# One ring of five PSUM banks for scores and jobs, and one weighting less between scores 3 and 4

## The chip, the cores and the metric

One of the cores of a Trainium2 chip runs the kernel. The metric is the device time of one execution in microseconds. The rest of this text calls the engines TensorE (PE in the profile; PEld is its weight load), VectorE (DVE), ScalarE (ACT), GpSimd (POOL) and SyncE (SP, which here only issues DMAs).

## What is computed

Two cross-attention layers, one after the other, over 8 batches: 56 queries of 512 channels (32 heads of 16), 1500 context positions. Layer 0 projects queries, keys and values; layer 1 takes the context itself as keys and values.

```python
# layer 0
Q = x @ Wq.T + bq;  K = ctx @ Wk.T + bk;  V = ctx @ Wv.T + bv     # 32 heads of 16
attn = softmax(where(mask, Q K^T / 4, -inf))
x = layernorm(x + (attn V) @ Wo.T + bo)
# layer 1
z = layernorm(x)
out = x + softmax(where(mask, (z @ Wq1.T) ctx^T / 4, -inf)) ctx @ Wout.T
```

## The kernel before

Work goes in 64 **units** `(layer, ct, b)`: one layer, one quarter `ct` of the channels (8 heads), one batch. `PLAN` lists them in order and interleaves the two layers of neighbouring batches, so unit u = 22 is (0,1,3) and 19 is (1,3,1). A unit has 6 **groups** g of 250 positions. For each group TensorE makes two **score** tiles (L747: 16 matmuls, the two tiles in the two halves of the rows at once; four passes, which are high and low parts of queries and keys and, fourth, row maxima and mask), ScalarE takes their exponentials into one of four `probs` buffers each (L948), and TensorE **weights** the values with them (`weigh`, L768, 16 matmuls, into `pv_ps`). GpSimd adds up the exponentials (L1212), and `total` (`sum`, L783) finishes the sums. The maxima of the next unit are made ahead: six **max rounds** `R` a unit (L707, two matmuls into two banks of their own, `max_ps`), each followed by two maxima on VectorE (L989); then `turn` (L713) turns them to rows and VectorE writes `max_rows` (L1001).

Between these stand the **jobs**: projections `K` (L670, 12 matmuls, read by ScalarE at L885 and then VectorE, `key_lo`, L969) and `V` (L683, 12 matmuls, copied by ScalarE at L900), `Q`, `z`, `Q1`, `out` (L795, added to `resid` by VectorE at L1123), `sum` and `turn`.

The order is written out by hand. `AFTER[u][g]` holds the tokens that follow the scores of group g of unit u, and each engine walks the same list and takes what concerns it. `plain(one, two, three)` makes the usual unit: group 0 is `OPEN`, and the jobs of `one`, `two` and `three` stand in groups 1, 3 and 5; a group without jobs has a `"weigh"` instead, which weights all groups up to the one before. A group with jobs has none, so that two weightings follow the next score. `START` is the order before the first unit: six V, three K, then V and max rounds in turn.

PSUM has eight banks here: three for scores (`sc_ps`, tile n in bank n % 3, so that a pair of tiles waits for the exponential of tile n - 2), two for max rounds, one for `pv_ps`, and two for jobs (`job_ps`, in turn: `Banks.before` gives the job two places back, whose reader TensorE waits for in `take_bank`). All waits of one engine are in its own order, so what stands behind a waiting instruction waits too.

Of the kernel before, what the change touches and what calls it, by code (L numbers as in the profile page):

```python
# [28 lines left out]
P = 128  # L29
# [7 lines left out]
RG = 2  # L37
# [12 lines left out]
SC = 3  # L50
# [35 lines left out]
def plain(one=(), two=(), three=(), **at):  # L86

    groups = [list(OPEN)]
    for g in range(1, G):
        stint = {1: one, 3: two, 5: three}.get(g, ())  # L90
        groups.append((list(stint) or ["weigh"]) + ["R"] * (g < G - 1) + list(at.get(f"g{g}", ())))
    return groups
# [62 lines left out]
class Banks:  # L155
# [30 lines left out]
    def slot(self, key):  # L186
        return self.where[key] % 2
# [29 lines left out]
def cross_attention(nc, x, xT, ctx, ctxT, mask0, mask1, mask0T, mask1T,  # L217
# [4 lines left out]
    with stack:  # L222
# [423 lines left out]
        def _(pe):  # L646
            def take_bank(key):

                if (old := banks.before(key)) is not None:
                    pe.wait_ge(free[banks.reader(old)], banks.freed(old))  # L650
                return job_ps[banks.slot(key)]
# [63 lines left out]
            def score(u, g, passes):  # L715
# [3 lines left out]
                if passes[0] == 0 and n + RG > SC:  # L719
                    pe.wait_ge(s_exp, n + RG - SC)  # L720
# [13 lines left out]
                for jj in range(GJ):  # L734
                    j = g * GJ + jj
                    t = slice(j * TP, (j + 1) * TP)
                    products = ((hi[:, t], qh), (lo[:, t], qh), (hi[:, t], ql), (max_keys[:, t], qm))
                    for m in passes:
                        x, y = products[m]
                        if m == 2 and j == 0:  # L740
                            pe.wait_ge(s_blk, 2 * u + 2)
                        if m == 3 and j == 0:
                            for one, batch in MASKS_IN.get(u, ()):
                                pe.wait_ge(s_maskw[one], (batch + 1) * 16)
                            pe.wait_ge(s_free_dve, banks.freed(("turn", u)))
# [134 lines left out]
        def _(act):  # L880
            def key_hi_part(key):
# [3 lines left out]
                nc.scalar.activation(key_hi[:, ct % 2, c * CW:(c + 1) * CW], job_ps[banks.slot(key)][:, 0:CW],  # L885
# [8 lines left out]
            def value_tile(key):  # L894
# [5 lines left out]
                nc.scalar.activation(e_flat[0:TP, j * H:(j + 1) * H], job_ps[banks.slot(key)][0:TP, :],  # L900
                                     ACT.Copy).then_inc(s_free_act, 1)

            def copy_numer(u):
# [4 lines left out]
                for n in range(2):  # L908
                    t = slice(n * S, (n + 1) * S)
                    nc.scalar.activation(job_ps[banks.slot(key)][:, NUMER][:, t], pv_ps[:, t], ACT.Identity, scale=hsel[:, n:n + 1]).then_inc(s_numer, 1)  # L910
# [3 lines left out]
            for k in range(KT):  # L914
                act.wait_ge(s_job, banks.done(("Q", k)))
                nc.scalar.activation(q0_all[:, k, :], job_ps[banks.slot(("Q", k))][:, 0:B * S], ACT.Identity,
# [15 lines left out]
            for u in range(NU):  # L932
                for g in range(G):
                    for h in range(RG):
# [13 lines left out]
                        nc.scalar.activation(tile_of(n).rearrange("p j c -> p (j c)"), sc_ps[n % SC][0:TP, 0:W], ACT.Exp).then_inc(s_exp, 1)  # L948
# [13 lines left out]
        def _(dve):  # L962
            def key_lo_part(key):
# [5 lines left out]
                nc.vector.scalar_tensor_tensor(out=key_lo[:, ct % 2, t], in0=job_ps[banks.slot(key)][:, 0:CW],  # L969
# [25 lines left out]
            def set_rows(u):  # L995
# [4 lines left out]
                bank = job_ps[banks.slot(key)][:, 0:PW]  # L1000
# [3 lines left out]
            def divide(u, step):  # L1004

                layer, ct, b = UNITS[u]
                bank = job_ps[banks.slot(("sum", u))]
# [91 lines left out]
            def turn_z(b):  # L1099
                key = ("z", b)  # L1100
                dve.wait_ge(s_job, banks.done(key))
                bank = job_ps[banks.slot(key)][:, 0:KT * S].rearrange("p (k s) -> p k s", k=KT)
# [4 lines left out]
            def queries1(b):  # L1107
                key = ("Q1", b)
                dve.wait_ge(s_job, banks.done(key))
                bank = job_ps[banks.slot(key)][:, 0:KT * S].rearrange("p (k s) -> p k s", k=KT)  # L1110
# [5 lines left out]
            def projected(key, step):  # L1116
# [4 lines left out]
                for p in range(2):  # L1121
                    c = slice(p * H // 2, (p + 1) * H // 2)
                    add = nc.vector.tensor_tensor(resid[0:S, c], job_ps[banks.slot(key)][p * HALF:p * HALF + S, 0:H // 2], resid[0:S, c], ALU.add)  # L1123
# [152 lines left out]
```

## Time and profile before

| | us |
|---|---|
| three runs | 1486.14, 1489.32, 1490.82 |
| median | 1489.32 |
| profiled execution | 1486.52 |
| its span, first to last instruction | 1484.6 |
| TensorE busy in it | 1418.8 |
| VectorE, GpSimd, ScalarE busy | 880.3, 678.1, 588.2 |
| mean granted TensorE clock | 0.99 |

A profile is one execution. Matmuls are pipelined, so a row's length is longer than what one costs in a stream: the distance from one block's start to the next one's is the block's price. The granted clock is a share of full speed, 1.00 for 2.4 GHz and 0.50 for 1.2 GHz. Times in a timeline count from the start of the span.

### The profile page before, as it was taken

To read this page: it belongs to the slowest core of one execution; us is meant where nothing else is said; L and a number is where in the kernel's file an instruction comes from. 1 tells how busy PE (TensorE), PEld (TensorE's weight loads), DVE (VectorE), ACT (ScalarE), POOL (GpSimd) and SP (SyncE) were. 2 spreads that over 40 slices of the span, in tenths; PEclk is the share of its full clock that TensorE was granted. 3 is DMA by queue.
4 is the path that set the end of the run, shared out by engine and by line. 5 is a ranking of instruction groups with operands and counts; after the bars stand their busy time and mean duration, and the time that the engine had idled before them with its cause. 6 is when DMAs were issued, how large, how long until landed. Compare 5 with 4: busy or idle time off the path is not lost.

```text
span 1484.6 us, 42586 instructions
## 1 busy us (share of the span) xinstructions
PE 1418.8 (96%) x18048; PEld 1132.1 (76%) x18048; DVE 880.3 (59%) x2292; ACT 588.2 (40%) x1194; POOL 678.1 (46%) x662
## 2 busy tenths in 40 slices
PE   5998999999999999999999999999999999999897
PEld 3777777877887778877888778887788777887775
DVE  5156536686366654667546773567636676457673
ACT  2234423453344433445234443344434443344343
POOL 0325224662356533564345633466334563256575
PEclk9999999999999999999999999999999999999999
DMA  9654432344514553236623466133441445221420
GB/s 348 212 191 174 173 126 84 122 157 149 182 64 150 172 196 126 84 131 216 215 79 115 136 202 237 57 123 128 168 151 64 147 140 197 77 64 58 138 67 28
DMA packets 117289, 209.66 MB, mean 141 GB/s; under 512 B 9724, under 2 KB 90492, under 8 KB 116508
## 3 DMA queue, kind: packets, MB, share of 16 engines
q1 hardware_dynamic: 116988, 206.60, 40.5%
q8 instruction: 143, 2.34, 0.7%
q10 hardware_dynamic: 112, 0.34, 0.1%
q14 instruction: 46, 0.38, 0.1%
HBM read 153.96 MB, written 76.57 MB: 155 GB/s over the span
## 4 chain that ended last, share of the span: by engine, by line
PE 81%; DVE 10%; DMA 4%; issue 3%; ACT 1%; POOL 0%; POOLq 0%; SPq 0%; ACTq 0%; DVEq 0%
PE sc_ps L747 19%; PE job_ps L670 18%; PE job_ps L683 17%; PE pv_ps L768 10%; PE max_ps L707 9%; DVE max_ps L989 5%; PE job_ps L783 4%; PE job_ps L795 2%; PE job_ps L813 2%; DVE recip L1010 2%; DMA max_keys<-mask_rows 1%; DVE xt_lo L976 1%; DMA wk_lo<-weights 1%; DVE chunk_max L989 1%; DMA weights<-in_Wk0T_dram 1%
## 5 line engine op out<-in xcount | busy, mean ns | idle before, releaser
L989 DVE CUSTOM_DVE_ANT_0 max_ps<-max_ps,bias_row 112x500 f32<-112x500 f32 x768 | 507.3, 701 | 302.1 <-PE max_ps L707 301.4
L1212 POOL TENSOR_TENSOR acc<-acc,probs 125x448 f32<-125x448 f32 x384 | 444.9, 1181 | 225.8 <-ACT probs L948 225.8
L948 ACT ACTIVATE probs<-sc_ps 125x448 f32<-125x448 f32 x768 | 380.6, 542 | 412.4 <-PE sc_ps L747 276.8
L1212 POOL TENSOR_TENSOR acc<-probs 125x448 f32<-125x448 f32 x128 | 144.7, 1151 | 374.0 <-ACT probs L948 374.0
L747 PE MATMUL sc_ps<-max_rows,max_keys 64*125 64x224 f32 x1536 | 226.8, 270 | 12.1 <-DVE max_rows L1001 9.4
L768 PE MATMUL pv_ps<-probs,vals 125*32 125x112 f32 x6144 | 206.0, 265 | 0.6 <-ACT probs L948 0.5
L747 PEld LDWEIGHTS sc_ps<-max_rows,max_keys 64*125 64x125 f32 x1536 | 171.3, 186 | 17.8 <-DVE max_rows L1001 10.2
L683 PE MATMUL job_ps<-wv_hi,xt_hi 128*125 128x512 f32 x384 | 159.0, 414 | 9.8 <-ACT vals L900 7.6
L768 PEld LDWEIGHTS pv_ps<-probs,vals 125*32 125x32 f32 x6144 | 139.4, 110 | 32.3 <-issue 1.0
L670 PE MATMUL job_ps<-xt_hi,wk_hi 128*128 128x500 f32 x384 | 156.8, 408 | 3.1 <-DVE xt_lo L976 3.1
L683 PE MATMUL job_ps<-wv_lo,xt_hi 128*125 128x512 f32 x384 | 152.1, 396 | 0.0
L683 PE MATMUL job_ps<-wv_hi,xt_lo 128*125 128x512 f32 x384 | 152.1, 396 | 0.0
L670 PE MATMUL job_ps<-xt_lo,wk_hi 128*128 128x500 f32 x384 | 149.4, 389 | 0.0
L670 PE MATMUL job_ps<-xt_hi,wk_lo 128*128 128x500 f32 x384 | 149.2, 388 | 0.0
L900 ACT ACTIVATE vals<-job_ps 125x512 f32<-125x512 f32 x96 | 57.3, 598 | 228.8 <-PE job_ps L683 194.2
L885 ACT ACTIVATE key_hi<-job_ps,cols 128x500 fp32r<-128x500 f32 x96 | 65.1, 678 | 196.5 <-PE job_ps L670 135.9
L747 PE MATMUL sc_ps<-blk_hi,key_hi 64*125 64x224 f32 x768 | 125.4, 287 | 0.7 <-ACT probs L948 0.7
L747 PE MATMUL sc_ps<-blk_hi,key_lo 64*125 64x224 f32 x792 | 121.9, 269 | 0.0
L747 PE MATMUL sc_ps<-blk_lo,key_hi 64*125 64x224 f32 x768 | 117.7, 269 | 0.0
L747 PE MATMUL sc_ps<-blk_hi,mem_hi 64*125 64x224 f32 x672 | 109.0, 287 | 2.4 <-DMA mem_lo<-context_lo 2.4
L989 DVE DVE_READ_ACCUMULATOR2_ANT chunk_max<- 112x1 f32 x768 | 108.9, 142 | 0.0
L969 DVE SCALAR_TENSOR_TENSOR key_lo<-job_ps,cols,key_hi 128x500 fp32r<-128x500 f32 x96 | 70.7, 737 | 63.7 <-ACT key_hi L885 62.8
(92 smaller groups left out, 2271.4 us busy)
## 6 DMA issues: line engine op xcount, KB each, us to landing
vals<-in_ctx_dram SPq DMA_DIRECT2D x32, 750.0 KB
context_turned<-in_ctxT_dram SPq DMA_DIRECT2D x7, 3000.0 KB, 18.5
mem_hi<-context_hi SPq DMA_DIRECT2D x28, 750.0 KB, 6.8
xt_lo<-context_turned SPq DMA_DIRECT2D x21, 1000.0 KB, 5.2
context_hi<-xt_hi SPq DMA_DIRECT2D x21, 1000.0 KB, 4.6
context_lo<-xt_lo SPq DMA_DIRECT2D x21, 1000.0 KB, 7.5
mem_lo<-context_lo SPq DMA_DIRECT2D x27, 750.0 KB, 4.4
wo<-in_Wo0T_dram SPq DMA_DIRECT2D x8, 1024.0 KB, 9.7
```

The source lines that it names most:

```text
L670: mm = pe.matmul(bank[:, 0:CW], x, y, start=k == 0 and m == 0, stop=k == KT - 1 and m == 2)
L683: mm = pe.matmul(bank[0:TP, :], x, y, start=k == 0 and m == 0, stop=k == KT - 1 and m == 2)
L707: pe.matmul(max_ps[h][0:PW, 0:CW], q2, keys[rows_of(h), c * CW:(c + 1) * CW], start=True, stop=True).then_inc(s_max, 1)
L747: mm = pe.matmul(sc_ps[(n + h) % SC][0:TP, jj * WH:(jj + 1) * WH], x[rows_of(h), :], y[rows_of(h), :], start=m == 0 and (jj == 0 or len(pa ...
L768: mm = pe.matmul(pv_ps[CG * p:CG * p + CG, 0:PW], vals[0:TP, v0, :], tile_of(n + h)[:, jj, q * PW:(q + 1) * PW], start=j == 0, stop=j == J ...
L783: mm = pe.matmul(bank[CG * p:CG * p + CG, 0:PW], vals[0:TP, ONES, :], x[h][:, jj, q * PW:(q + 1) * PW], start=n == 0 and jj == 0, stop=n = ...
L885: nc.scalar.activation(key_hi[:, ct % 2, c * CW:(c + 1) * CW], job_ps[banks.slot(key)][:, 0:CW], ACT.Identity, bias=cols[:, 1, ct:ct + 1]) ...
L900: nc.scalar.activation(e_flat[0:TP, j * H:(j + 1) * H], job_ps[banks.slot(key)][0:TP, :], ACT.Copy).then_inc(s_free_act, 1)
L948: nc.scalar.activation(tile_of(n).rearrange("p j c -> p (j c)"), sc_ps[n % SC][0:TP, 0:W], ACT.Exp).then_inc(s_exp, 1)
L969: nc.vector.scalar_tensor_tensor(out=key_lo[:, ct % 2, t], in0=job_ps[banks.slot(key)][:, 0:CW], scalar=cols[:, 1, ct:ct + 1], in1=key_hi[ ...
L989: nc.vector.tensor_tensor_reduce(out=bank, in0=bank, in1=bias_row[:, layer, c * CW:(c + 1) * CW], scale=1.0, scalar=FLOOR, op0=ALU.add, op ...
L1212: nc.gpsimd.tensor_tensor(acc[0:TP, h, :], first, probs[0:TP, n % RING * W:(n % RING + 1) * W], ALU.add).then_inc(s_acc, 1)
```

## The change

The three score banks and the two job banks become five banks `work_ps` (`WORK = 5`). `Banks` lists all their users in the order in which TensorE writes them, score tiles and jobs alike, and user n takes bank n % 5. TensorE waits for the reader of the user five places back: for a score tile its exponential, for a job what it waited for before. `score` takes a bank for each of its two tiles before its first matmul, so it has two waits where it had one. Readers on ScalarE and VectorE only address the banks by their new names.

Apart from that, `plain` puts no `"weigh"` in group 3 when `two` is empty. In those 27 units (0, 1, 2, 5, 6, 7, 9, 13 to 15, 21 to 23, 29 to 31, 37 to 39, 45 to 47, 54, 55, 59, 61, 62) the weighting of group 2 follows score 4, together with that of group 3. Of these, 21 have jobs in group 1 and six (5, 9, 54, 59, 61, 62) have none.

```diff
@@ -47,7 +47,7 @@
 CG = 32
 UL = KT
 RING = 4
-SC = 3
+WORK = 5
 EPS = 1e-5
 MASKED = -(2.0 ** 127)
 FLOOR = -1e37
@@ -88,7 +88,7 @@
     groups = [list(OPEN)]
     for g in range(1, G):
         stint = {1: one, 3: two, 5: three}.get(g, ())
-        groups.append((list(stint) or ["weigh"]) + ["R"] * (g < G - 1) + list(at.get(f"g{g}", ())))
+        groups.append((list(stint) or ["weigh"] * (g != 3)) + ["R"] * (g < G - 1) + list(at.get(f"g{g}", ())))
     return groups
 
 
@@ -157,20 +157,24 @@
 
 
     def __init__(self):
-        jobs = [("Q", ct) for ct in range(KT)] + [x for x in START if x != "R"] + [("turn", 0)]
+        users = [("Q", ct) for ct in range(KT)] + [x for x in START if x != "R"] + [("turn", 0)]
         for u, groups in enumerate(AFTER):
-            for x in (x for tokens in groups for x in tokens):
-                if x == "sum":
-                    jobs.append(("sum", u - 1))
-                elif x in ("z", "Q1"):
-                    jobs.append((x, self.batch(u)))
-                elif x[0] in ("K", "V", "out"):
-                    jobs.append(x)
+            for g, tokens in enumerate(groups):
+                users += [("score", u * TU + g * RG + h) for h in range(RG)]
+                for x in tokens:
+                    if x == "sum":
+                        users.append(("sum", u - 1))
+                    elif x in ("z", "Q1"):
+                        users.append((x, self.batch(u)))
+                    elif x[0] in ("K", "V", "out"):
+                        users.append(x)
             if u + 1 < NU:
-                jobs.append(("turn", u + 1))
-        self.jobs = jobs + [("sum", NU - 1), ("out", 1, B - 1)]
+                users.append(("turn", u + 1))
+        self.users = users + [("sum", NU - 1), ("out", 1, B - 1)]
+        self.place = {key: n for n, key in enumerate(self.users)}
+        assert len(self.place) == len(self.users)
+        self.jobs = [x for x in self.users if x[0] != "score"]
         self.where = {key: n for n, key in enumerate(self.jobs)}
-        assert len(self.where) == len(self.jobs)
 
     @staticmethod
     def batch(u):
@@ -184,7 +188,7 @@
         return {"V": "act", "Q": "act", "K": "key"}.get(key[0], "dve")
 
     def slot(self, key):
-        return self.where[key] % 2
+        return self.place[key] % WORK
 
     def done(self, key):
 
@@ -196,8 +200,8 @@
 
     def before(self, key):
 
-        n = self.where[key] - 2
-        return self.jobs[n] if n >= 0 else None
+        n = self.place[key] - WORK
+        return self.users[n] if n >= 0 else None
 
 
 class Steps:
@@ -278,10 +282,9 @@
         pair_of = sb("pair_of", [P, PR])
         hsel = sb("hsel", [P, 2])
 
-        sc_ps = [psum(f"sc_ps{n}", [P, 512]) for n in range(SC)]
         max_ps = [psum(f"max_ps{n}", [P, 512]) for n in range(2)]
         pv_ps = psum("pv_ps", [P, 512])
-        job_ps = [psum(f"job_ps{n}", [P, 512]) for n in range(2)]
+        work_ps = [psum(f"work_ps{n}", [P, 512]) for n in range(WORK)]
 
         q0_dram = nc.dram_tensor("queries0", [P, KT, B * S], F32, kind="Internal").ap()
         bias_dram = nc.dram_tensor("bias_rows", [2, B * J, TP], BF16, kind="Internal").ap()
@@ -646,9 +649,12 @@
         def _(pe):
             def take_bank(key):
 
-                if (old := banks.before(key)) is not None:
+                old = banks.before(key)
+                if old is not None and old[0] == "score":
+                    pe.wait_ge(s_exp, old[1] + 1)
+                elif old is not None:
                     pe.wait_ge(free[banks.reader(old)], banks.freed(old))
-                return job_ps[banks.slot(key)]
+                return work_ps[banks.slot(key)]
 
             def project_key(key):
                 _, n, b = key
@@ -716,8 +722,7 @@
                 layer, ct, b = UNITS[u]
                 n = u * TU + g * RG
                 apart = layer and b == B - 2 and ct == UL - 1
-                if passes[0] == 0 and n + RG > SC:
-                    pe.wait_ge(s_exp, n + RG - SC)
+                tiles = [take_bank(("score", n + h)) if passes[0] == 0 else work_ps[banks.slot(("score", n + h))] for h in range(RG)]
                 if passes[0] == 0 and g == 0:
                     if layer == 0:
                         pe.wait_ge(s_free_key, banks.freed(K(ct * NC + NC - 1, b)))
@@ -744,7 +749,7 @@
                                 pe.wait_ge(s_maskw[one], (batch + 1) * 16)
                             pe.wait_ge(s_free_dve, banks.freed(("turn", u)))
                         for h in range(RG):
-                            mm = pe.matmul(sc_ps[(n + h) % SC][0:TP, jj * WH:(jj + 1) * WH], x[rows_of(h), :], y[rows_of(h), :],
+                            mm = pe.matmul(tiles[h][0:TP, jj * WH:(jj + 1) * WH], x[rows_of(h), :], y[rows_of(h), :],
                                            start=m == 0 and (jj == 0 or len(passes) == 4), stop=m == 3, skip_group_check=len(passes) < 4)
                             if m == 3 and jj == GJ - 1:
                                 mm.then_inc(s_score, 1)
@@ -945,7 +950,7 @@
                         if g == G - 1 and h == RG - 1:
                             for one, batch in MASKS_IN.get(u + 1, ()):
                                 load_masks(act, one, batch)
-                        nc.scalar.activation(tile_of(n).rearrange("p j c -> p (j c)"), sc_ps[n % SC][0:TP, 0:W], ACT.Exp).then_inc(s_exp, 1)
+                        nc.scalar.activation(tile_of(n).rearrange("p j c -> p (j c)"), work_ps[banks.slot(("score", n))][0:TP, 0:W], ACT.Exp).then_inc(s_exp, 1)
                     for x in AFTER[u][g]:
                         if x == "split":
                             split_hi(pieces // PIECES + 1, pieces % PIECES)
```

## Rows read from the trace of the kernel before

**Rows 1.** The page: span, busy time of each engine, chain by engine.

```profile
span 1484.6 us, 42586 instructions
...
PE 1418.8 (96%) x18048; PEld 1132.1 (76%) x18048; DVE 880.3 (59%) x2292; ACT 588.2 (40%) x1194; POOL 678.1 (46%) x662
...
PE 81%; DVE 10%; DMA 4%; issue 3%; ACT 1%; POOL 0%; POOLq 0%; SPq 0%; ACTq 0%; DVEq 0%
```

**Rows 2.** List of waits: who for whom, us, times, longest.

```profile
PEld sc_ps L747 <- ACT probs L948: 18.6, 76, 0.7
...
PE max_ps L707 <- DVE chunk_max L989: 12.2, 50, 0.4
```

**Rows 3.** Timeline of TensorE at the start: start, us, ..., count [idle before].

```profile
31.54 0.40 PE L683 MATMUL job_ps<-wv_hi,xt_lo 128*125 128x512 f32 x1
39.55 0.79 PE L683 MATMUL job_ps<-wv_hi,xt_hi 128*125 128x512 f32 x1 [7.61 <-ACT vals L900]
...
63.85 0.48 PE L707 MATMUL max_ps<-key_hi,blk_hi 64*112 64x500 f32 x2
```

**Rows 4.** Timeline of the other engines at the start.

```profile
38.92 1.07 ACT L900 ACTIVATE vals<-job_ps 125x512 f32<-125x512 f32 x2
...
39.19 4.55 POOL L1193 TENSOR_TENSOR wk_lo<-wk_lo,wk_hi 128x2048 fp32r<-128x2048 f32 x1 [38.74 <-ACT wk_hi L924]
56.63 0.56 POOL L1186 TENSOR_TENSOR blk_hi<-q_hi,hmask 128x224 fp32r<-128x224 f32 x1 [12.90 <-DVE q_lo L1033]
...
55.85 0.28 DVE L1031 CAST q_hi<-q_lo 128x224 fp32r<-128x224 f32 x1 [27.72 <-DMA q_lo<-queries]
```

**Rows 5.** Timeline of TensorE in unit 22, first row of each block.

```profile
609.65 0.48 PE L707 MATMUL max_ps<-mem_hi,blk_hi 64*112 64x500 f32 x2
609.97 0.26 PE L747 MATMUL sc_ps<-blk_hi,key_hi 64*125 64x224 f32 x2
...
610.93 0.97 PE L768 MATMUL pv_ps<-probs,vals 125*32 125x112 f32 x32
611.84 0.48 PE L707 MATMUL max_ps<-mem_hi,blk_hi 64*112 64x500 f32 x2
612.23 0.37 PE L747 MATMUL sc_ps<-blk_hi,key_hi 64*125 64x224 f32 x2
...
613.30 0.59 PE L768 MATMUL pv_ps<-probs,vals 125*32 125x112 f32 x16
613.82 0.48 PE L707 MATMUL max_ps<-mem_hi,blk_hi 64*112 64x500 f32 x2
...
615.61 0.63 PE L707 MATMUL max_ps<-mem_hi,blk_hi 64*112 64x500 f32 x2
```

**Rows 6.** Timeline in unit 22: exponentials, a round's second maximum.

```profile
611.64 0.98 ACT L948 ACTIVATE probs<-sc_ps 125x448 f32<-125x448 f32 x2 [1.20 <-PE pv_ps L768]
...
612.95 0.72 DVE L989 CUSTOM_DVE_ANT_0 max_ps<-max_ps,bias_row 112x500 f32<-112x500 f32 x1
```

**Rows 7.** Timeline of TensorE and VectorE in unit 61, a split round.

```profile
1441.35 0.47 PE L707 MATMUL max_ps<-xt_hi,blk_hi 64*112 64x500 f32 x1 [0.31 <-DVE chunk_max L989]
1441.99 0.48 PE L707 MATMUL max_ps<-xt_hi,blk_hi 64*112 64x500 f32 x1 [0.17 <-DVE chunk_max L989]
...
1443.27 0.59 PE L768 MATMUL pv_ps<-probs,vals 125*32 125x112 f32 x16
...
1442.51 0.69 DVE L989 CUSTOM_DVE_ANT_0 max_ps<-max_ps,bias_row 112x500 f32<-112x500 f32 x1
```

**Rows 8.** Timeline of TensorE and VectorE in unit 19, around V3.

```profile
531.74 0.50 PE L683 MATMUL job_ps<-wv_hi,xt_hi 128*125 128x512 f32 x1
...
531.20 0.87 DVE L1123 TENSOR_TENSOR resid<-job_ps,resid 56x256 f32<-56x256 f32 x2
```

**Rows 9.** Windows: length, busy us by engine, granted clock, DMA, GB/s.

```profile
37.19:44.02 6.83, 4.47 (x11) 3.49 (x12) 0.00 (x0) 2.79 (x3) 4.55 (x1) 0.50 0.57 162
...
515.06:518.47 3.41, 3.41 (x69) 2.89 (x67) 0.00 (x0) 0.98 (x2) 0.00 (x0) 0.50 0.33 122
```

More of the change, by code:

```diff
@@ L884, in key_hi_part @@
                 act.wait_ge(s_job, banks.done(key))
-                nc.scalar.activation(key_hi[:, ct % 2, c * CW:(c + 1) * CW], job_ps[banks.slot(key)][:, 0:CW],
+                nc.scalar.activation(key_hi[:, ct % 2, c * CW:(c + 1) * CW], work_ps[banks.slot(key)][:, 0:CW],
                                      ACT.Identity, bias=cols[:, 1, ct:ct + 1]).then_inc(s_key_hi, 1)
@@ L899, in value_tile @@
                     act.wait_ge(s_pv, AT[0, UL - 1, b - 1] * G + j // GJ + 1)
-                nc.scalar.activation(e_flat[0:TP, j * H:(j + 1) * H], job_ps[banks.slot(key)][0:TP, :],
+                nc.scalar.activation(e_flat[0:TP, j * H:(j + 1) * H], work_ps[banks.slot(key)][0:TP, :],
                                      ACT.Copy).then_inc(s_free_act, 1)
@@ L909, in copy_numer @@
                     t = slice(n * S, (n + 1) * S)
-                    nc.scalar.activation(job_ps[banks.slot(key)][:, NUMER][:, t], pv_ps[:, t], ACT.Identity, scale=hsel[:, n:n + 1]).then_inc(s_numer, 1)
+                    nc.scalar.activation(work_ps[banks.slot(key)][:, NUMER][:, t], pv_ps[:, t], ACT.Identity, scale=hsel[:, n:n + 1]).then_inc(s_numer, 1)
             act.wait_ge(s_bq, 1)
@@ L915, in _ @@
                 act.wait_ge(s_job, banks.done(("Q", k)))
-                nc.scalar.activation(q0_all[:, k, :], job_ps[banks.slot(("Q", k))][:, 0:B * S], ACT.Identity,
+                nc.scalar.activation(q0_all[:, k, :], work_ps[banks.slot(("Q", k))][:, 0:B * S], ACT.Identity,
                                      bias=cols[:, 0, k:k + 1], scale=SCALE).then_inc(s_free_act, 1)
@@ L968, in key_lo_part @@
                 dve.wait_ge(s_key_hi, b * L0_KEYS + n + 1)
-                nc.vector.scalar_tensor_tensor(out=key_lo[:, ct % 2, t], in0=job_ps[banks.slot(key)][:, 0:CW],
+                nc.vector.scalar_tensor_tensor(out=key_lo[:, ct % 2, t], in0=work_ps[banks.slot(key)][:, 0:CW],
                                                scalar=cols[:, 1, ct:ct + 1], in1=key_hi[:, ct % 2, t].bitcast(F32),
@@ L999, in set_rows @@
                 dve.wait_ge(s_job, banks.done(key))
-                bank = job_ps[banks.slot(key)][:, 0:PW]
+                bank = work_ps[banks.slot(key)][:, 0:PW]
                 nc.vector.tensor_tensor(max_rows[:, :, :], bank.unsqueeze(1).to_broadcast(shape),
@@ L1006, in divide @@
                 layer, ct, b = UNITS[u]
-                bank = job_ps[banks.slot(("sum", u))]
+                bank = work_ps[banks.slot(("sum", u))]
                 dve.wait_ge(s_numer, 2 * u + 2)
@@ L1101, in turn_z @@
                 dve.wait_ge(s_job, banks.done(key))
-                bank = job_ps[banks.slot(key)][:, 0:KT * S].rearrange("p (k s) -> p k s", k=KT)
+                bank = work_ps[banks.slot(key)][:, 0:KT * S].rearrange("p (k s) -> p k s", k=KT)
                 nc.vector.tensor_tensor(zT[:, :, :], bank, cols[:, 3, :].unsqueeze(2).to_broadcast([P, KT, S]), ALU.mult).then_inc(s_free_dve, 1)
@@ L1109, in queries1 @@
                 dve.wait_ge(s_job, banks.done(key))
-                bank = job_ps[banks.slot(key)][:, 0:KT * S].rearrange("p (k s) -> p k s", k=KT)
+                bank = work_ps[banks.slot(key)][:, 0:KT * S].rearrange("p (k s) -> p k s", k=KT)
                 nc.vector.tensor_scalar(q_hi[1][:, :, :], bank, SCALE, None, ALU.mult).then_inc(s_q1, 1)
@@ L1122, in projected @@
                     c = slice(p * H // 2, (p + 1) * H // 2)
-                    add = nc.vector.tensor_tensor(resid[0:S, c], job_ps[banks.slot(key)][p * HALF:p * HALF + S, 0:H // 2], resid[0:S, c], ALU.add)
+                    add = nc.vector.tensor_tensor(resid[0:S, c], work_ps[banks.slot(key)][p * HALF:p * HALF + S, 0:H // 2], resid[0:S, c], ALU.add)
                     if p == 0:
```

## Prediction

> **What bounds the kernel now.** I read the page first. TensorE is busy 1418.8 of 1484.6 us, and 81% of the chain that ended last is its own [rows 1]. It is the bound almost throughout, so only two things can move the time: less idle or slow time between its blocks, or a cheaper order of the blocks. The list of waits then says who stops it. Weight loads of the scores wait for exponentials 76 times, 18.6 us in all, and max rounds wait 50 times for VectorE's maxima [rows 2]. Weight loads run ahead of their matmuls, so 18.6 us is no price. The price is the spacing of blocks in the timeline, which is why I cut the timeline of a usual unit (22) and of the start into blocks. The profiled execution took 1486.5 us around its span of 1484.6; the median of the runs is 1489.3, 2.8 above it. Sums are made against 1486.5.
>
> **The start.** With two job banks, value tile V2 needs the bank of V0, and ScalarE copies V0 only at 38.92, behind the split of wk. TensorE stands from 31.8 to 39.55, a wait of 7.61 [rows 3, 4]. In a ring of five the order of takers is Q0 to Q3, V0 to V5, K0: V2, V3 and V4 take the banks of Q1, Q2 and Q3, long free, and V5 that of V0. Value tiles are 12 matmuls 0.23 apart, 2.79 us. V2 would start at 31.8, V5 at 40.1 (V0 is copied by 39.5), and K0 would be due at 42.9. Two later gates show then. K0 reads wk_lo, ready at 39.19 + 4.55 = 43.74. So K0 at 43.8, K1, K2 and V6 at 2.7 each, and the first max round is due at 54.9. It reads the spread queries, which end at 56.63 + 0.56 = 57.19, because their DMA lands only at 55.8 [rows 4]. That transfer hangs on nothing that TensorE does here. So the first max round starts at about 57.3 instead of 63.85: **-6.5 us**. Ends: -9.0 if the queries came in time, -4 if the rest of the start shifts less. I take -6.5, since both gates are rows. Loads after it are released by TensorE's own progress, so I expect nothing to take it back.
>
> **A score that waits for its bank.** With three score banks, group g+1's first tile needs the exponential of group g's first. Score 3 of unit 22 starts 0.39 after its max round and takes 1.07 to the weighting; score 2, which did not wait, took 0.32 and 0.96 [rows 5]. So a stop costs 0.07 + 0.11, about **0.18 us**, though hardly any idle time is shown. The first exponential of group 2 ends about 612.2 (half of the pair that starts at 611.64 [rows 6]), where score 3 starts. The exponentials are late because of the four probs buffers: those of group g wait until weighting g-2 is done, and behind a group with a projection that weighting comes only after the next score. In the ring, score tiles take the banks of users five places back. I set every taker against the end of its new predecessor in this trace: all but two kinds have at least 1.0 us to spare. So these 76 stops go.
> Where does the gain stay? Thirty-three times a projection follows, or another chain that hangs on the score: scores 3 and 5 in units 12, 20, ..., 52 (12 stops), score 5 in six units each of (0,3,b), (1,3,b) and (0,2,b) (18), and three in units 53 and 58. 33 x 0.18 = **-6.0 us**. About 20 others stand in the 21 units treated next. The rest precede a `turn` that waits for max_cols anyway, or lie in the last unit, which GpSimd's sums hold: 0.
>
> **Dropping the weighting in group 3** concerns 27 units (`two` empty). What it saves: two weightings together take 0.91 (610.93 to 611.84), one alone 0.52 (613.30 to 613.82), so joining them is worth 0.13 [rows 5]. What it uncovers: that weighting was the cover of VectorE's two maxima per max round. In unit 22 the maxima of the round at 611.84 end at 612.95 + 0.72 = 613.67 [rows 6], and a round's second matmul starts about 0.12 after that: the one at 613.82 just made it. Without the weighting it is due at 613.13, so its second matmul waits until 613.78, 0.65 late. What such a split round costs is shown in unit 61: matmuls at 1441.35 and 1441.99, and the weighting at 1443.27, 1.28 after the second [rows 7]. So all that is behind moves with the late one. By hand for unit 22: second matmul 613.78, both weightings 613.78 + 1.28 = 615.06, next round 615.06 + 0.91 = 615.97, against 615.61 before. Before, that round was itself split by 0.15 (0.63 for the pair instead of 0.48 [rows 5]), so the loss is 0.36 - 0.15 = **0.2 us**, with the relief of score 3 already in it. Exponentials of group 4 now wait for weighting 2, as they do in units with a projection there; score 5 no longer waits for them. **21 x 0.2 = +4.2 us**. In the six units without a projection in group 1 (5, 9, 54, 59, 61, 62) the round before score 3 was split by 0.64 already. The next would be due at 1443.27, and its second matmul may go at 1442.51 + 0.69 + 0.12 = 1443.32, 0.05 late [rows 7], so joining pays: 0.12 to 0.26 by the same steps, -0.17 each, **-1.0**. Bounds: -0.13 (no exposure) to +0.39 (no relief) a unit, -3.5 to +10 over 27. I take the middle because it is worked from one unit's rows and the others repeat them.
> The Trainium skill (TensorEngine Tiling (Array Packing), Key Properties) says that changing the tiling mode drains TensorE, and a weighting stands in another mode than scores and max rounds. By that rule alone 27 joined weightings would give 27 x 0.13 = 3.5 us; the trace agrees with the 0.13, but puts the cover above it.
>
> **A new wait.** In the six units (1,3,b) V3 takes the bank of `out`, whose reader is VectorE's addition to resid: 531.20 + 0.87 = 532.07, while V3 started at 531.74 [rows 8]. Behind V3 all of TensorE's queue stands: 532.15 - 531.74, 0.4 us, and score 3 there also waits for key_lo, so it gains nothing. **+2.4 us**, ends 1.5 and 4.
> The second wait per score (384 more) is not in this trace. A max round's two matmuls each carry a wait and still start together (one row of 0.48 for two [rows 5]); so I take 0, ends 0 and 0.05 each. Nothing moves to another queue, no DMA is added.
>
> **Sum:** -6.5 - 6.0 + 4.2 - 1.0 + 2.4 = -6.9 us, -0.46%: 1479.6 in a profiled execution, 1482.4 against the median. I give **1481**.
>
> **Rivals.**
> (a) The clock takes part of the start back. TensorE was stopped before the stretch 37.19 to 44.02 at granted clock 0.50, and again before 515.06 to 518.47 [rows 9], while most of the stops of 1 to 2 us elsewhere were not followed by one. The new stop of 2.4 us before the first max round may be: half of 3.4 or 6.8 us, 1.7 to 3.4 lost. 1482.7 to 1484.4. Chance 0.22.
> (b) The maxima bind harder: 0.39 a unit over 21 units instead of 0.2, and V3's wait at its upper end. +4 and +1.6: 1486.6, no change. For it: VectorE's lateness carries from round to round. Against: two free rounds follow. Chance 0.16.
> (c) Slower: the added wait costs TensorE's sequencer 0.05 us per score, 384 x 0.05 = +19: 1500. It decides from 0.02 us. Against it stand the paired matmuls [rows 5]. Chance 0.04.
> (d) Slower by the clock. Many short stops could halve it more often: ten more stretches like that at 515.06 are +17: 1498. The trace speaks against it, for its 76 bank stops left only five such stretches, and those stops go. Chance 0.03. The Trainium skill (TensorE: Matmul & The Clock Gate, A second HAM failure mode: psum-queue depth-cycling) tells of a kernel that cycled through PSUM banks and oscillated so; the trace does not agree so far.
> (e) The ring does nothing at the start, because something else holds V2: 1487.5. Chance 0.05.
> The forecast has 0.50. A measurement of this kernel can tell about 0.3% (4.5 us) from no change. Faster by more: nearly all of the forecast, over half of (a): 0.64. Within: (b), (e), the rest of (a), the forecast's upper end: 0.28. Slower: 0.08. Range 1475 to 1487: the forecast with the bounds of the start and of the maxima, (a) and most of (b).
>
> **What would show it.** V2 right behind V1 near 31.8, the first max round near 57.3 with a wait for the spread queries; no score waiting for ScalarE except at the end; in unit 22 a max round of group 3 split by 0.65; V3 of (1,3,b) waiting for resid at L1123, six times. The granted clock behind 57 decides (a). The prediction is wrong if the unsplit rounds stay unsplit, or if scores are longer than 0.96 without a wait.

## The result and the profile after

| | before | changed |
|---|---|---|
| median | 1489.01 | 1473.37 |
| range | 1486.14 to 1490.82 (4) | 1472.77 to 1475.03 (4) |
| ratio, 95% interval | | 0.9898 [0.9881, 0.9916] |
| profiled execution | 1486.52 | 1472.77 |
| its span | 1484.6 | 1471.0 |

The forecast was 8.3 us less; measured are 15.6 less, below the range. Two more timings of the changed kernel, unchanged, gave 0.9907 and 0.9921 (the experiments below), 12.2 and 12.5 us less. So 12 to 16 us is what has to be explained.

The page of the changed kernel, and the waits of TensorE (engine, line, tile, who for whom: us in all, times, longest); they answer to [rows 1, 2]:

```profile
span 1471.0 us, 42910 instructions
PE 1405.9 (96%) x18048; PEld 1128.6 (77%) x18048; DVE 879.1 (60%) x2292; ACT 587.9 (40%) x1194; POOL 678.3 (46%) x662
PE 78%; DVE 12%; issue 4%; DMA 3%; ACT 1%; POOL 1%; POOLq 0%; SPq 0%; ACTq 0%; DVEq 0%
```

```profile
PE max_ps L713 <- DVE chunk_max L994: 13.3, 54, 0.4
...
PE work_ps L689 <- DVE resid L1128: 0.5, 3, 0.2
PE work_ps L752 <- DMA max_keys<-mask_rows: 0.2, 1, 0.2
...
PEld work_ps L689 <- DVE resid L1128: 2.0, 6, 0.3
...
PEld work_ps L752 <- ACT probs L953: 0.3, 2, 0.2
```

Score tiles waited for exponentials 76 times, 18.6 us; now twice, 0.3. The maxima now stop 54 rounds (50 before). The new wait for `resid` is there, six times in the weight loads.

**The start.** TensorE and GpSimd in the timeline; beside [rows 3, 4]:

```profile
31.67 0.40 PE L689 MATMUL work_ps<-wv_hi,xt_hi 128*125 128x512 f32 x1
...
43.66 0.47 PE L676 MATMUL work_ps<-xt_hi,wk_hi 128*128 128x500 f32 x1 [0.65 <-issue]
...
56.14 0.48 PE L713 MATMUL max_ps<-key_hi,blk_hi 64*112 64x500 f32 x2 [1.32 <-POOL blk_hi L1191]
```

```profile
38.95 4.61 POOL L1198 TENSOR_TENSOR wk_lo<-wk_lo,wk_hi 128x2048 fp32r<-128x2048 f32 x1 [38.51 <-ACT wk_hi L929]
55.53 0.56 POOL L1191 TENSOR_TENSOR blk_hi<-q_hi,hmask 128x224 fp32r<-128x224 f32 x1 [11.97 <-DVE q_lo L1038]
```

V2 stands right behind V1 (forecast 31.8), K0 behind wk_lo (43.8), the first max round behind the spread queries (57.3; their transfer landed 1.1 us earlier). From 63.85 to 56.14 is -7.7.

**Unit 22**, TensorE's timeline from the weighting ahead of group 3's round on; beside [rows 5]:

```profile
602.57 0.47 PE L713 MATMUL max_ps<-mem_hi,blk_hi 64*112 64x500 f32 x1
603.21 0.48 PE L713 MATMUL max_ps<-mem_hi,blk_hi 64*112 64x500 f32 x1 [0.16 <-ACT probs L953]
603.31 0.34 PE L752 MATMUL work_ps<-blk_hi,key_hi 64*125 64x224 f32 x1
...
604.48 0.97 PE L773 MATMUL pv_ps<-probs,vals 125*32 125x112 f32 x32
605.39 0.47 PE L713 MATMUL max_ps<-mem_hi,blk_hi 64*112 64x500 f32 x2
```

The round is split by 0.64, the weighting follows 1.27 behind its second matmul, the next round 0.91 later: the prediction had 0.65, 1.28 and 0.91.

**V3** of unit 19, TensorE and VectorE; beside [rows 8]:

```profile
521.45 0.50 PE L689 MATMUL work_ps<-wv_hi,xt_hi 128*125 128x512 f32 x1 [0.15 <-DVE resid L1128]
```

```profile
520.97 0.43 DVE L1128 TENSOR_TENSOR resid<-work_ps,resid 56x256 f32<-56x256 f32 x1
521.42 0.69 DVE L1027 BATCH_NORM_STATS2 stats<-resid 56x6 f32<-56x512 f32 x1
```

I divided both timelines into units and took the difference of each unit's length. Units that do the same agree within 0.05 us, but for units 2 and 55 (+0.38):

| part | forecast | in the traces |
|---|---|---|
| start | -6.5 | -7.7 |
| weighting dropped, jobs in group 1 | 21 x +0.20 | 20 x +0.23, unit 2 -0.3 |
| the same, no jobs there | 6 x -0.17 | -0.10 to -0.26, -1.0 in all |
| scores 3 and 5 of units 12, 20, ... 52 | 6 x -0.36 | 6 x -0.36 |
| score 5 of (0,3,b), of (0,2,b) | 12 x -0.18 | 6 x -0.18, 6 x -0.06 |
| (1,3,b): V3's wait less score 5 | 6 x +0.22 | 6 x +0.20 |
| scores of units 53 and 58 | 3 x -0.18 | -0.4 and -0.4 |
| units 3 and 4 | none | +0.1 to +0.3, and -0.4 |
| all | -6.9 | about -8 |

(The expectations below still reckon with -6.7 for all of it and +1.0 for all but the start. The units add up to -8, and to about -0.2 without the start: unit 2 doesn't lose 0.24 as its like do, and unit 4 gains 0.4.)

So nearly every block is as forecast, and the measured gain is up to twice that. What is left differs between executions of one kernel, and two things do: the wait for the mask rows in score 0 of (1,3,b), and stretches at granted clock 0.50. In these two profiles, 13.6 us apart, 8 are the blocks, 2.7 the mask rows, and 3.1 two stretches at half clock that the kernel before had at 515.05 and 1009.99 and the changed one has not: units 19 and 41 are 1.6 longer in it. So part of the 15.6 is chance.

### The profile page after: what moved, and what is told of

It is laid out like the page before. It is cut to its first block, busy times and chain, and to the rows that moved or that the text cites. A ratio compares the mean times of both kernels' runs of the same rounds, so it can differ in the third digit from the quotient of the medians.

```text
span 1471.0 us, 42910 instructions
## 1 busy us (share of the span) xinstructions
PE 1405.9 (96%) x18048; PEld 1128.6 (77%) x18048; DVE 879.1 (60%) x2292; ACT 587.9 (40%) x1194; POOL 678.3 (46%) x662
## 4 chain that ended last, share of the span: by engine, by line
PE 78%; DVE 12%; issue 4%; DMA 3%; ACT 1%; POOL 1%; POOLq 0%; SPq 0%; ACTq 0%; DVEq 0%
PE work_ps L676 18%; PE work_ps L752 18%; PE work_ps L689 16%; PE pv_ps L773 9%; PE max_ps L713 9%; DVE max_ps L994 5%; PE work_ps L788 3%; DVE xt_lo L981 2%; PE work_ps L800 2%; PE work_ps L818 2%; DVE recip L1015 2%; DMA wk_lo<-weights 1%; ACT probs L953 1%; DVE chunk_max L994 1%; DMA weights<-in_Wk0T_dram 1%
## 5 line engine op out<-in xcount | busy, mean ns | idle before, releaser
L953 ACT ACTIVATE probs<-work_ps 125x448 f32<-125x448 f32 x768 | 380.6, 542 | 408.0 <-PE work_ps L752 268.0
L752 PE MATMUL work_ps<-max_rows,max_keys 64*125 64x224 f32 x1536 | 224.0, 270 | 10.2 <-DVE max_rows L1006 9.9
L752 PEld LDWEIGHTS work_ps<-max_rows,max_keys 64*125 64x125 f32 x1536 | 169.4, 186 | 15.6 <-DVE max_rows L1006 10.6
L689 PE MATMUL work_ps<-wv_hi,xt_hi 128*125 128x512 f32 x384 | 157.8, 411 | 3.0 <-issue 1.1
L676 PE MATMUL work_ps<-xt_hi,wk_hi 128*128 128x500 f32 x384 | 157.0, 409 | 3.7 <-DVE xt_lo L981 3.1
L689 PE MATMUL work_ps<-wv_lo,xt_hi 128*125 128x512 f32 x384 | 151.6, 395 | 0.0
L689 PE MATMUL work_ps<-wv_hi,xt_lo 128*125 128x512 f32 x384 | 151.5, 395 | 0.0
L676 PE MATMUL work_ps<-xt_lo,wk_hi 128*128 128x500 f32 x384 | 149.7, 390 | 0.0
L676 PE MATMUL work_ps<-xt_hi,wk_lo 128*128 128x500 f32 x384 | 149.2, 389 | 0.0
L752 PE MATMUL work_ps<-blk_hi,key_hi 64*125 64x224 f32 x768 | 121.0, 278 | 0.0
```

The lines of the kernel that those rows point to most:

```text
L676: mm = pe.matmul(bank[:, 0:CW], x, y, start=k == 0 and m == 0, stop=k == KT - 1 and m == 2)
L689: mm = pe.matmul(bank[0:TP, :], x, y, start=k == 0 and m == 0, stop=k == KT - 1 and m == 2)
L752: mm = pe.matmul(tiles[h][0:TP, jj * WH:(jj + 1) * WH], x[rows_of(h), :], y[rows_of(h), :], start=m == 0 and (jj == 0 or len(passes) == 4) ...
```

## Experiments: the parts of the change

In the diffs, `...` stands for the rest of a line.

**Ring alone**: the weighting goes back into group 3.

```diff
-        ... (list(stint) or ["weigh"] * (g != 3)) ...
+        ... (list(stint) or ["weigh"]) ...
```

> The ring of five banks alone; the weighting in group 3 is back in all 27 units. Theory A (the steps of the prediction, read block by block from the traces): in the 21 units with jobs in group 1 the dropped weighting costs 0.43 us against the ring alone (+0.24 measured in the changed kernel, -0.19 worked out without the drop), and in the six others it gains 0.17, so the ring alone is 21 x 0.43 - 1.0 = 8 us faster than the changed kernel: 1465, ratio to the kernel before 0.984. Theory B (joined weightings save a mode change each and the cover costs nothing): 3.5 us slower than the changed kernel, 1477, ratio 0.992.

Measured 1469.74 (1466.75 to 1472.4), 0.986 [0.9839, 0.988]. Of the 21 units, 20 are 0.17 shorter than before instead of 0.23 longer: the dropped weighting costs, the ring pays.

**Drop alone**: the old banks, `["weigh"] * (g != 3)`.

> The dropped weighting alone, with the banks of before (three for scores, two for jobs). Theory A: split max rounds as in the changed kernel, and score 5 now waits for the exponential of group 4, which waits for the late weighting: +0.39 in each of 21 units, about 0 in the six others: 1489 + 8 = 1497, ratio 1.0055. Theory B: 27 joined weightings at 0.13: 1485.5, ratio 0.9976.

1500.11, 1.0064 [1.0048, 1.0081]: slower, as worked out. Exposed maxima outweigh joined weightings, and the score's bank stop comes on top: +0.39 in 20 of the 21 units, as forecast. The six others, forecast at about 0, were 0.24 to 0.49 longer.

**The start's stop put back** into the changed kernel: V2 to V5 of the first batch wait for the value tile two places back again.

```diff
+                if b == 0 and 2 <= j < 6:
+                    pe.wait_ge(s_free_act, banks.freed(V(j - 2, 0)))
```

> The changed kernel, with the start's stop put back: value tiles 2 to 5 of the first batch also wait until ScalarE has copied the one two before. Theory A: the start is worth 7.7 us by itself (first max round 63.6 instead of 55.9) and nothing else moves: 1473.4 + 7.7 = 1481, ratio 0.995. Theory C (the start's gain is partly taken back later, and the rest of the change is worth more): 1476 or less. In the trace a stretch at half clock returns near 37 us.

1482.34, 0.9945 [0.993, 0.996]; TensorE's stop for ScalarE is there again (8.10 us). Beside the changed kernel's three ratios (0.9898, 0.9907, 0.9921) the start is worth 3.6 to 7 us. But without it the rest still gains 0.55%, 8 us, though its blocks sum to about -0.2 us. That was the first sign that something beside the blocks had become shorter.

**Waits doubled**: a score waits twice for each bank's old user (some 370 fulfilled waits more).

> The changed kernel with every wait of a score or a job for an exponential issued twice (some 370 more wait instructions on TensorE, already fulfilled when they come). Theory A: a wait that is already fulfilled costs nothing in TensorE's stream: 1473.4, ratio 0.9898. The rival of the prediction: 0.05 us each, +18 us: 1492, ratio 1.002.

1481.69 (1476.66 to 1490.46), 0.9949 [0.993, 0.9968]. Blocks were 0 to 0.05 longer; the profiled execution stands 4.5 us behind the changed one, 3.3 of it for the mask rows. So neither theory came out: the waits have no price of 0.05 each, and yet the kernel is slower by 0.28 to 0.51%. The median lies 4.5 us above the profiled execution and the runs spread over 14 us, which no trace shows.

## Experiments: the mask rows

ScalarE's queue issues the mask rows (23 KB) at the end of each unit (0,3,c), while SP issues two stores of 1 MB. Waits of TensorE for them in a second profiled execution of the kernel before (first fence) and in that of the changed kernel's third timing (second fence; its second timing has no such row):

```profile
PE sc_ps L747 <- DMA max_keys<-mask_rows: 5.7, 6, 1.7
```

```profile
PE work_ps L752 <- DMA max_keys<-mask_rows: 1.9, 1, 1.9
```

In the first profile of before the row said 2.6 us, 4 times; the prediction's base was an execution with few such waits.

**Masks first**: in both kernels SP waits for the mask rows ahead of the stores.

```diff
+                sp.wait_ge(s_maskw[0], 16 * (d + 1))
                 keep(d, 0)
                 behind_maxima(AT[1, 3, b])
```

> The kernel before, in which SyncE waits for the landing of the next mask rows (fourth row of the scores of units (1,3,b)) before it issues the stores of xt_hi and xt_lo that compete with them. In the profile before, the max round ahead of that score stood 0.29 to 2.02 us, 3.4 us over the floor in six units. Theory V (the part of the gain that the blocks don't show is waits for these rows and stretches at half clock, which differ between executions): these waits go, 1491 - 5 = 1486, ratio 0.9965. Theory S (the changed kernel gains that part everywhere by itself): no change, 1491, ratio 1.0, since the waits seen in one execution are chance.

> The changed kernel with the same edit. Its profile shows only 0.65 us of such waits. Theory V: it gains less than the kernel before, 0 to 2 us, 1472, and the two differ by 10 to 14 us instead of 15 to 17 (7 us from the blocks, 2 from the start's stretch at half clock, the rest from later stretches). Theory S: they still differ by 16 us.

Before with it: 1480.38, 0.9961 [0.9947, 0.9975], as Theory V had it. Changed with it: 1477.35, 0.9941 [0.9923, 0.9959], not below the changed kernel (0.9898), which had been timed on another chip, and only 3.0 below the kernel before with the same edit, where both theories had 10 to 16. Their two profiled executions are 6.7 apart. Inconclusive across chips: the same kernel gave 0.9894 in the next set.

**The fold ahead of the split** in group 1 of (1,3,b), on top, so that `resid` is read earlier; and **best**, which also drops the weighting only where group 1 has no jobs: `["weigh"] * (g != 3 or bool(one))`.

```diff
-                ... g1=("split", ("add", 0, c), LN[0]) ...
+                ... g1=(("add", 0, c), "split", LN[0]) ...
```

> The kernel of the run before this one, and VectorE adds out to resid ahead of a split in group 1 of units (1,3,b), so the bank that value tile V3 takes comes free 0.67 us earlier. Theory A (V3's wait costs 0.37 us in each of six units): -2.2 us, 1470. Rival (VectorE's lateness is only moved, as the split comes later and something waits for it): no gain.

> The same, and the weighting of group 3 is dropped only where group 1 has no jobs either (six units instead of 27). Theory A: 21 x 0.43 = 9.0 us faster than the run before this one: 1461, ratio 0.980. Theory B (joined weightings pay): 2.7 us slower than it.

1473.49, 0.9923 [0.9905, 0.9941], and 1467.14 (1467.03 to 1467.49), 0.9873 [0.9856, 0.989]. The fold takes the 0.2 us out of (1,3,b): V3's wait was real, and came from VectorE's order. The median fell by 3.9 us, of which these units show 1.3. The best one keeps the ring and leaves out the weightings that cost. It lies 6.3 us below the run before it, where 9.0 were forecast: 20 of the 21 units are 0.4 shorter, but its profile has a stretch at half clock at 59.02, which costs it 3.3 at the start.

**All of it again, side by side**:

> The kernel before, unchanged, as a kernel of its own beside its own runs. It shows how far a ratio of a kernel to itself strays, and gives a second profiled execution of it. Both theories: ratio 1.000 within 0.002. In the trace, Theory M (the 8 us that the blocks do not explain are waits for the mask rows, of which the first profile of the kernel before held few for that kernel): the pitches of the maxima round ahead of score 3 in the six units (1, 3, b) sum to clearly more over the floor of 0.29 us than in the changed kernel. Theory C (they lie in TensorE's clock, which is not the same in two executions): the granted clock of the execution is again 0.985 to 0.990 and the stretches at half clock are as many or more, whatever the mask rows do.

> The changed kernel, unchanged, timed a second time and with more runs. If the ratio measured first (0.9898) holds, the 8 us are the change's own and Theory M or C has to find them on TensorE's path: 0.988 to 0.992. Theory D (the first four runs were favourable draws: the same kernel with the masks awaited before the stores had runs from 1473.5 to 1480.5 us): 0.993 to 0.995, near the block sum of -6.7 us, which is 0.9955.

> The changed kernel with SP waiting for the mask rows before it issues the two 1 MB stores, a second time and beside the changed kernel itself. In the traces the maxima round ahead of score 3 sat at its floor of 0.29 us in all six units (1, 3, b) with this edit, and the changed kernel's profile had only 0.6 us over the floor to give. Theory M: 0 to 1 us below the changed kernel of this call. Theory D: the same 0 to 1 us, both near 0.994. Against both: it is slower than the changed kernel by 3 us or more, as the first measurement of each would have it (0.9941 against 0.9898); then the wait on SP costs something of its own.

> The shared ring, the weighting between scores 3 and 4 dropped only where the chunk of score 3 has no jobs at all, the fold ahead of the split, and the mask rows as they were (SP does not wait). It ran at 1467.1 us, 0.9873, with the mask rows awaited first. By the blocks it is the changed kernel less 21 times 0.41 us (8.6) and less six times 0.2 us (1.2): 9.8 us below the changed kernel of this call; with Theory M another 0 to 6 us comes back through the mask rows, so 4 to 10 us below it.

Before against itself 1.0006 [0.9993, 1.0019]; changed 1476.85, 0.9907 [0.989, 0.9925]; changed with masks first 1475.13, 0.9894 [0.9876, 0.9913]; best without masks first 1468.78, 0.9854 [0.9837, 0.9872], 8.1 below the changed one. The changed kernel's gain stands, so Theory D falls.

> The kernel before with SP waiting for the mask rows ahead of its two 1 MB stores, beside its own pair on one chip. Theory M (the missing 6 to 8 us are mostly mask waits of the kernel before): 3.5 to 6.6 us below the kernel before, 0.9955 to 0.9975. Theory C (they lie in the clock, the mask waits are small): 0 to 3 us below, 0.998 to 1.000.

> The changed kernel with the start's stop put back and the masks awaited first: against the kernel before with the masks awaited first (the run above) only the steady part of the change is left. By the blocks that is +1.0 us, so the same time within 2 us. If the ring's steady part is worth more than the blocks show (Theory C, a higher clock away from the start), it lies 3 to 6 us below it.

> The changed kernel with the masks awaited first. By the blocks 6.7 us below the kernel before with the same edit, and 7.7 below the run above; Theory C: 10 us or more below the kernel before with the same edit. It lies 0 to 1.5 us below the changed kernel itself.

> The changed kernel itself once more, beside the three others: 0.989 to 0.991 of the kernel before by both theories. Theory M: what it gains on the kernel before is the 6.7 us of the blocks and what the run first named gains.

| on one chip | us | ratio |
|---|---|---|
| before | 1490.63 | |
| before, masks first | 1482.02 | 0.9947 [0.993, 0.9964] |
| changed, start's stop back, masks first | 1481.12 | 0.9942 [0.9923, 0.9961] |
| changed, masks first | 1476.18 | 0.9914 [0.9894, 0.9933] |
| changed | 1478.09 | 0.9921 [0.9903, 0.9939] |

With the mask rows out of both, the change is worth 1482.02 - 1476.18 = 5.8 us (blocks: 8; the first set gave 3.0), its start 1481.12 - 1476.18 = 4.9 (blocks: 7.7) and its steady part 0.9 (blocks: 0.2). Awaiting the mask rows gains 8.6 us in the kernel before and 1.9 in the changed one, 6.7 of the 12.5 us here; each ratio is known to about 0.2%, 3 us. Theory M holds in kind; its upper end was 6.6.

The traces show more than the wait itself. With the mask rows awaited, all 48 uses in the eight profiles come 3.88 to 3.92 us behind their issue, so that is TensorE's own distance. In the twelve others, 15 of 72 uses come 5.64 us or later, and behind seven of these 15 the granted clock falls to 0.50 within 1.0 us, as at 515.05 and 515.83 in the two profiles of before; behind none of the other 105 it does. Such a stretch makes the unit 1.6 us longer. That can be the 2 us beyond 6.6; no run separates it.

**Why shorter waits?** One such place in the second profiles of before (first two fences: SP's and ScalarE's queues, then TensorE; start, us) and changed:

```profile
509.08 0.40 SPq L454 DMA_DIRECT2D context_hi<-xt_hi  x1
509.52 0.50 SPq L455 DMA_DIRECT2D context_lo<-xt_lo  x1
...
509.70 0.50 ACTq L403 DMA_DIRECT2D max_keys<-mask_rows  x1
```

```profile
515.51 0.50 PE L747 MATMUL sc_ps<-max_rows,max_keys 64*125 64x224 f32 x4 [1.70 <-DMA max_keys<-mask_rows]
```

```profile
504.36 1.49 SPq L457 DMA_DIRECT2D context_hi<-xt_hi  x1
505.90 0.62 SPq L458 DMA_DIRECT2D context_lo<-xt_lo  x1
...
505.11 0.50 ACTq L406 DMA_DIRECT2D max_keys<-mask_rows  x1
```

```profile
508.99 0.40 PE L752 MATMUL work_ps<-max_rows,max_keys 64*125 64x224 f32 x4
```

From the masks' issue to their use: 515.51 - 509.70 = 5.81 against 508.99 - 505.11 = 3.88 us. In the changed kernel SP's issue took 1.49 us instead of 0.40, so the second store starts behind the mask rows. The DMA view of 502 to 511 us there has a row that 507 to 516 us of before lacks:

```profile
q8 instruction: 1, 0.02, 0.7%
```

It is a load of TensorE's program: 16 KB, 0.6 us ahead of the masks' issue. TensorE has 36614 instructions in the traces of before and 36938 in those of the changed kernel, with 143 and 144 such loads, so one load holds 256 of them.

In the profiles of the twelve kernels that leave the masks unawaited, at the five later places each (the first has its stores earlier), 23 had such a load 0.1 to 0.7 us ahead, and all of them used the masks after 3.88 to 4.17 us; 24 had none within 2.5 us ahead, and 21 of those took 4.31 to 6.18; in the other three SP issued its first store only behind the mask rows (by 0.07, 0.15 and 0.41 us). The 13 places left are mixed: eleven with a load 1.05 to 2.48 us ahead, six of them at 3.88 to 3.92 and five at 4.45 to 5.82, and two with a load just behind the issue, at 4.50 and 5.69. The one wait of the changed kernel's third timing, 1.9 us, is at the one place of its five that has no load.

Counted in the traces, the mask rows are issued when TensorE has begun instruction 237 to 242, modulo 256, in the changed kernel and 182, 143, 104, 65, 26, 243 before. (The expectation below counts instructions that the traces leave out too, and has other numbers for the same places.) The change's 324 added instructions moved it. The two last kernels are meant to move nothing else: 128 instructions at the very start, while TensorE has nothing to do; and in the kernel before one more wait, fulfilled by then, for the scores of groups 1 to 5.

```diff
+            for _ in range(256):
+                pe.wait_ge(s_fill, 1)
             pe.wait_ge(s_q0w, 32)
```

```diff
                     pe.wait_ge(s_exp, n + RG - SC)
+                    if g:
+                        pe.wait_ge(s_exp, n + RG - SC)
```

> The changed kernel with 128 more instructions on TensorE (each a wait long fulfilled) at its very start, where it stands until 8.88 us anyway: all later instructions move by half of a fetch of 256. Theory F (the fetch of TensorE's instructions beside the mask rows is what shortens the waits for them): the fetches no longer stand within 1 us ahead of the mask rows' issue, SP's issue of the first store takes 0.40 us again, the waits for the mask rows come back (3.5 to 8 us in six units, as in the kernel before), and the kernel takes 4 to 7 us more than unchanged: 0.994 to 0.996. Theory G (the waits are shorter for another reason, or by chance): nothing changes, 0.990 to 0.992.

> The kernel before with a second, already fulfilled wait ahead of the scores of groups 1 to 5 of every unit: 320 more instructions on TensorE, nothing else. They bring the place of the mask rows among its instructions to exactly that of the changed kernel (modulo 256: 207, 216, 225, 234, 243, 252). Theory F: fetches stand 0.2 to 0.7 us ahead of the mask rows, SP's issue of the first store is stretched, the waits fall from 3.5 to 6.6 us to under 2, and the kernel gets faster by 3 to 6 us although it only does more: 0.996 to 0.998. Theory G: 0.999 to 1.001, or slower by what 320 waits cost (0 to 5 us).

Changed, moved by half a page: 1483.62, 0.9976 [0.9961, 0.9991]. Its waits:

```profile
PE work_ps L869 <- DVE hmask L1061: 14.8, 1, 14.8
...
PE work_ps L752 <- DMA max_keys<-mask_rows: 5.7, 5, 2.1
```

The mask rows' place is 109 to 114 now. The loads are gone from the five later ones and the waits are back, 5.7 us against 0 to 1.9; two of them are followed by a stretch at half clock (509.88 and 1045.78). The padding wasn't free, as it was meant to be (256 waits, two to an instruction): its instructions stand 0.106 us apart, from 0.94 to 14.5, TensorE's first matmul waits until 14.8 instead of 8.88, and the first scores are 3.1 us late. By the ratios the kernel takes 8 to 12 us more than the changed one. The profiled execution takes 11.8 more than the first of it: 3.1 are the padding's, 5.5 the mask rows' and 2.4 the stretches' behind them.

Before, moved to the changed kernel's places: 1489.29, 1.0009 [0.9991, 1.0027], no gain. Its waits:

```profile
PE sc_ps L749 <- DMA max_keys<-mask_rows: 0.9, 3, 0.4
```

The mask rows' place is 237 to 242, as in the changed kernel. The waits for them fell from 2.6 and 5.7 us to 0.9, as Theory F says, with loads within 0.35 us at four of the six places and no stretch at half clock there. But 39 of the 63 units grew, by 0.04 to 0.2 us: unit 22 by 0.09, around score 3, and unit 12 by as much again at score 5. There the tile really waits for its exponential, and the second wait comes behind that stop. That is about 4 us in all, about as much as the masks gave. So the shorter waits are shown in both directions, the gain in time in one only.

## Why the prediction was wrong, and where it was right

The failed step is the one under **A new wait**: "Nothing moves to another queue, no DMA is added", together with the sum's base. No DMA was added, but 324 instructions were, and they moved the loads of TensorE's program to the mask rows. The waits there fell from 2.6 and 5.7 us to 0.2, 0 and 1.9 in the profiles, and in the side by side set awaiting the mask rows was worth 8.6 us before and 1.9 after. The prediction priced the second wait per score (0 to 0.05, for 384 of them) and never its place in the program. It also took the mask wait of its one execution, 2.6 us, for a constant and never named it, though the page's chain by line had it:

```profile
PE sc_ps L747 19%; PE job_ps L670 18%; PE job_ps L683 17%; PE pv_ps L768 10%; PE max_ps L707 9%; DVE max_ps L989 5%; PE job_ps L783 4%; PE job_ps L795 2%; PE job_ps L813 2%; DVE recip L1010 2%; DMA max_keys<-mask_rows 1%; DVE xt_lo L976 1%; DMA wk_lo<-weights 1%; DVE chunk_max L989 1%; DMA weights<-in_Wk0T_dram 1%
```

The rest of the 15.6 is chance in part: two stretches at half clock that the first profile of before has and that of the changed kernel has not, 3.1 us, one of them behind the longest mask wait.

- Start: -7.7 for -6.5 in the first profile, both gates as named; the rest is a transfer 1.1 us earlier.
- Bank stops: the 0.18 held except in (0,2,b), where 0.06 was left: the next round, after `turn`, took the rest. Unit 4, which the list of stops lacks, gained 0.4 at score 3.
- Dropped weighting: 0.23 for 0.20, except in unit 2, and -1.0 for -1.0. The split of 0.64, the relief at score 5 and the cover by rows 5 to 7 all came as worked out.
- V3's wait: right as a net; the fold ahead of the split removes it, which shows its cause.
- Rival (a), the clock after the new stop, came true in some executions only. Windows of the changed kernel's second profile (length, busy time of PE, PEld, DVE, ACT, POOL, granted clock, DMA, GB/s):

```profile
57.91:61.32 3.41, 3.29 (x8) 2.37 (x9) 2.78 (x7) 0.00 (x0) 3.41 (x3) 0.50 0.01 2
```

The first profile has 1.00 in that window; the first turn comes 3.3 us later here. It stood in four of the twelve profiled kernels with the ring and no stop for V2. The start's price is therefore between -7.7 and -4.4 (4.9 side by side), one reason why 5.8 was measured for 8. "Nothing to take it back" was wrong in those executions.
- Rival (c), waits cost: not in the ring, where blocks kept their length even with the waits doubled (that kernel's slower median stays open); about 0.09 each behind a real stop.
- Rival (d), more stretches at half clock with the ring: did not happen. Mean clock 0.994 and 0.989 in two profiles, 0.990 and 0.988 before. Between 155 and 1300 us and in the stretch from 80 to 100 us, away from the mask waits, nine such stretches stand in the six profiles with the old banks and 17 in the fourteen with the ring. The Trainium skill (TensorE: Matmul & The Clock Gate, A second HAM failure mode: psum-queue depth-cycling) tells of oscillation when a kernel cycles through PSUM; with five banks in rotation these traces don't agree.

What stays open: why a program load delays SP's issue, shown as a coincidence in time and by moving it, not by its mechanism; the 2 us by which awaiting the masks gained more than forecast; and why the change gives 3.0 and 5.8 us, not 8, once both kernels await them. Half clock is part of it: in the two profiles behind 5.8, which are 4.9 apart, it takes 2.4 of the start back, and the changed kernel has one stretch more elsewhere, 1.5 us.

## What to carry to other kernels

Divide the timeline into blocks and price each: that gave nearly every steady term here within 0.1 us a unit. Then look for waits that differ between executions (a small transfer beside large ones), since an edit can move them without touching them, by the length of the program alone. Take them out of both kernels, here by awaiting the small transfer ahead of the large stores, before a difference under 1% is put down to the edit. And run the parts of a change by themselves: here the ring alone (0.986) is better than the ring with the dropped weighting.

## What the runs showed of the hardware

- A 23 KB load issued 0.5 us behind a 1 MB store was used up to 6.18 us after its issue, and after 3.88 to 3.92, where TensorE comes to it by itself, in all 48 places where the stores were held back. The Trainium skill (DMA: Bandwidth & Descriptors, Issuing engines are not separate DMA queues) has all queues on the same engines; the trace agrees: the masks' own queue did not protect them.
- A load of TensorE's program beside them shortened that wait, and 128 instructions more or less turned it on and off (0 to 1.9 against 5.7 us).
- Behind seven of the 15 longest of these waits, and none of the shorter ones, the granted clock fell to 0.50 within 1.0 us; at 515.05 that cost 1.6 us more.
- A fulfilled wait adds about 0.09 us behind a real stop and nothing measurable in a running stream; 128 instructions of them in a row on an idle TensorE stand 0.106 us apart and put its first matmul 5.9 us off.
